# Attention and feed-forward kernel: q, k and next tokens transposed by DMA, and three PSUM banks in turn for maxima and transposed sums

### What is the reference?

```python
q = _rope(heads(x @ w_q.T)); k = _rope(heads(x @ w_k.T)); v = heads(x @ w_v.T)
scores = jnp.einsum('bhqd,bhkd->bhqk', q, k) * SCALE
scores = jnp.where(tok_mask, scores, -jnp.inf)      # causal, by blocks of 64 tokens
ctx = jnp.einsum('bhqk,bhkd->bhqd', softmax(scores), v)
x = layernorm(x + ctx @ w_o.T)
h = _silu(x @ w_gate) * (x @ w_up)
x = layernorm(x + sparsify_2to4(h) @ w_down)
```

### Which lines change?

The transposes of q and k rows, of the rows with their maxima (groups 1 to 3) and of the split tokens go from TensorE and a ScalarE copy to DMA transposes from SBUF to SBUF, all issued by SyncE in one order. Only the two transposes with maxima of group 0 stay on TensorE in each batch. The layout of qks changes so that a pair's rows of all tiles lie side by side. Maximum products of groups 1 to 3 and the transposed sums take the banks X0, X1 and C in turn, and each waits for the reader of the use three turns back. The first six maximum products of group 1 no longer come ahead of the steps; in the first 8 steps of group 0 there are three of them a step instead. VectorE's wait for three constants becomes one for five, with w_o and w_fd among them; the output stores stand in SyncE's order behind the transposes.

```diff
-AHEAD = 6
+AHEAD = 8
...
-        qks = sb("qks", [P, ST, NHG * 2 * HG, FW], F16)
+        qks_flat = sb("qks", [P, 2 * NHG * 2 * ST * 2 * FW], F16)
+        qks = qks_flat[:, :].rearrange("p (s g t h f) -> p s g t h f", s=2, g=NHG * 2, t=ST, h=2)
+        all_rows = qks_flat[:, :].rearrange("p (s r f) -> p s r f", s=2, f=FW)
...
-        T = C.bitcast(F16)
-        back = C.rearrange("p (t h d) -> p t h d", t=GT, h=HG)
         O = M
+        RING = (X[:, 0, :], X[:, 1, :], C)
...
         def max_jobs(g, s):
 
-            return (g + 1, AHEAD + 2 * s) if AHEAD + 2 * s < 2 * NX else (g + 2, AHEAD + 2 * s - 2 * NX)
-
-        def tile_banks(c, t):
-
-            return (S[0] if t % 2 else S[2]), (S[1][:, 0, 0:KD * P] if c == 0 else S[2][:, 1, D:D + KD * P]).bitcast(F16)
+            if g == 0 and s < AHEAD:
+                return ((1, 3 * s, 3 * s + 3),)
+            low = AHEAD + 2 * s
+            return ((g + 1, low, low + 2),) if low < 2 * NX else ((g + 2, low - 2 * NX, low - 2 * NX + 2),)
+
+        turns, jobs = {}, []
+        for g in range(NHG):
+            for s in range(STEPS):
+                jobs += [("max", of, m) for of, low, high in max_jobs(g, s) if of < NHG for m in range(low, high)]
+                if s == 1 and g > 0:
+                    jobs.append(("sum", g - 1, 1))
+                if s == 9:
+                    jobs.append(("sum", g, 0))
+        jobs.append(("sum", NHG - 1, 1))
+        for turn, job in enumerate(jobs):
+            turns[job] = turn
+
+        def max_bank(g, m):
+
+            return X[:, m % 2, :] if g == 0 else RING[turns["max", g, m] % 3]
+
+        def sum_bank(g, half):
+
+            return RING[turns["sum", g, half] % 3]
+
+        def ring_bank_read(b, turn):
+
+            if turn < 2:
+                return mx_ok, group(b, 0)(2 * NX, LEAD + 2 * NX - 1 + turn)
+            if turn == 2:
+                return f2_ok, 2 * b
+            kind, g, i = jobs[turn - 3]
+            if kind == "max":
+                return mx_ok, group(b, g)(2 * NX, LEAD + i + 1)
+            return cn_ok, group(b, g)(2, LEAD + i + 1)
+
...
-        def t_bank(g, pair, s):
-
-            if g == 0:
-                return halves(S[2])[1 - s]
-            return halves(S[1])[s] if (g, pair) == (1, 0) else T
-
-        def q_max_bank(g, pair):
-            return halves(S[1])[pair] if g == 0 else T
+        def q_max_bank(pair):
+            return halves(S[1])[pair]
...
+            def x_turned(c, t):
+                k = c * ST + t
+                wait(sync, xs_low, k + 1)
+                wait(sync, qkv_mm, k - 1)
+                sync.dma_start_transpose(xt[:, t % 2, :, :, :].rearrange("p a f c -> p (a f) c"),
+                                         xs[:, t % 2, :, :].rearrange("p a c -> p (a c)")).then_inc(xt_in[t % 2], 16)
+
+            def turned_rows(b, g, pair):
+
+                n = b * NHG + g
+                before = n - (3 if pair == 0 and g == 3 else 2)
+                if g == 0:
+                    wait(sync, sc_mm, STEPS * n)
+                elif g == 3 or (g, pair) == (2, 1):
+                    wait(sync, sc_mm, STEPS * (before + 1))
+                wait(sync, qk_in[pair], 32 * n)
+                for tiles, s in ((kT, 1), (qT, 0)):
+                    sync.dma_start_transpose(of_pair(tiles, g, pair).rearrange("p (t c) -> p t c", t=ST),
+                                             rows_of(g, s, pair)).then_inc(qk_in[pair], 16)
+
+            def q_max_turned(b, g, pair):
+                wait(sync, nm_ok, group(b, g)(2, LEAD + pair + 1))
+                q_max_landed(sync, b, g, pair, 1)
+                sync.dma_start_transpose(of_pair(qT, g, pair).rearrange("p (t c) -> p t c", t=ST),
+                                         rows_of(g, 0, pair)).then_inc(qmT, 16)
+
+            def stored(b):
                 for g in range(2):
                     wait(sync, ln_ok, LN["f", b, g] + 1)
                     first = b * ST + g * GT
                     sync.dma_start(io["out"][:, first:first + GT, :], rows(b, g)).then_inc(out_st, 16)
+
+            for b in range(NB):
+                for t in range(ST):
+                    x_turned(b, t)
+                wait(sync, ca_ok, (b + 1) * ST)
+                wait(sync, low_ok, (b + 1) * ST)
+                wait(sync, zeroed, b + 1)
+                if b == 0:
+                    sync.wait_ge(setup, 3)
+                    sync.wait_ge(ready, 2)
+                for pair in range(2):
+                    turned_rows(b, 0, pair)
+                wait(sync, hs_ok, 4 * b)
+                turned_rows(b, 1, 0)
+                turned_rows(b, 1, 1)
+                turned_rows(b, 2, 0)
+                for g in range(1, NHG):
+                    q_max_turned(b, g, 0)
+                    q_max_turned(b, g, 1)
+                    if g == 1:
+                        turned_rows(b, 2, 1)
+                        turned_rows(b, 3, 0)
+                    if g == 2:
+                        turned_rows(b, 3, 1)
+                if b > 0:
+                    stored(b - 1)
+            stored(NB - 1)
...
-            def qk_copied(b, g, pair, s):
-                wait(act, kq_mm, group(b, g)(4, 2 * pair + (1 - s) + 1))
-                dst = of_pair(qT if s == 0 else kT, g, pair)
-                act.activation(dst, t_bank(g, pair, s), ACT.Copy).then_inc(kq_ok, 1)
-
-            def q_max_copied(b, g, pair):
-                wait(act, tm_mm, group(b, g)(2, pair + 1))
-                act.activation(of_pair(qT, g, pair), q_max_bank(g, pair), ACT.Copy).then_inc(qm_ok, 1)
+                act.activation(part(t, 0, 2), by_head(ro[:, :, :], 0), ACT.Copy)
+                act.activation(part(t, 1, 1), by_head(ro[:, :, :], 1), ACT.Copy).then_inc(ca_ok, 1)
+
+            def q_max_copied(b, pair):
+                wait(act, tm_mm, 2 * b + pair + 1)
+                act.activation(of_pair(qT, 0, pair), q_max_bank(pair), ACT.Copy).then_inc(qm_ok, 1)
...
-            dve.wait_ge(consts, 16 * 3)
+            dve.wait_ge(consts, 16 * 5)
...
-            def x_transposed(c, t):
+            def qkv(c, t):
                 k = c * ST + t
-                wait(pe, xs_low, k + 1)
-                wait(pe, xt_ok, k)
-                if c > 0:
-                    wait(pe, qkv_ok, k)
+                xt_landed(pe, k)
+                wait(pe, qkv_ok, k - 1 if c == 0 else k)
                 if c > 0 and t == 0:
                     wait(pe, mx_ok, LEAD + c * NHG * 2 * NX)
-                for a in range(2):
-                    for f in range(KD):
-                        at = (a * KD + f) * P
-                        last = pe.transpose(tile_banks(c, t)[1][:, at:at + P], xs[:, t % 2, a, f * P:(f + 1) * P], ident_h[:, :])
-                last.then_inc(tx, 1)
-
-            def qkv(c, t):
-                k = c * ST + t
-                wait(pe, xt_ok, k + 1)
-                wait(pe, qkv_ok, k - 1 if c == 0 else k)
-                bank = tile_banks(c, t)[0] if c == 0 else S[2]
+                bank = tile_bank(c, t)
...
-            def rows_transposed(dst, g, pair, s, done):
+            def q_max_transposed(b, pair):
+                wait(pe, nm_ok, group(b, 0)(2, LEAD + pair + 1))
                 for t in range(ST):
-                    last = pe.transpose(dst[:, t * P:(t + 1) * P], rows_of(g, s, pair, t), ident_h[:, :])
-                last.then_inc(done, 1)
-
-            def qk_transposed(b, g, pair, s):
-                rows_transposed(t_bank(g, pair, s), g, pair, s, kq_mm)
-
-            def q_max_transposed(b, g, pair):
-                wait(pe, nm_ok, group(b, g)(2, LEAD + pair + 1))
-                rows_transposed(q_max_bank(g, pair), g, pair, 0, tm_mm)
-
-            def first_rows(c, pair):
-                if pair == 0:
-                    wait(pe, ca_ok, (c + 1) * ST)
-                    wait(pe, low_ok, (c + 1) * ST)
-                    wait(pe, zeroed, c + 1)
-                    wait(pe, qkv_ok, (c + 1) * ST)
-                for s in (1, 0):
-                    if pair == 1:
-                        wait(pe, kq_ok, group(c, 0)(4, 2 - s))
-                    qk_transposed(c, 0, pair, s)
+                    last = pe.transpose(q_max_bank(pair)[:, t * P:(t + 1) * P], rows_of(0, 0, pair)[:, t * P:(t + 1) * P], ident_h[:, :])
+                last.then_inc(tm_mm, 1)
 
             def for_maximum(b, g, m):
                 pair, k = divmod(m, NX)
                 head = 64 * (k % 2)
                 q = group(b, g)
                 if k == 0:
-                    wait(pe, kq_ok, q(4, 4 if g == 0 else 2 * pair + 2))
-                wait(pe, mx_ok, q(2 * NX, LEAD + m - 1))
+                    wait(pe, qk_in[pair], q(32, 32))
+                if (g, m) == (0, 0):
+                    wait(pe, qkv_ok, (b + 1) * ST)
+                if g == 0:
+                    wait(pe, mx_ok, q(2 * NX, LEAD + m - 1))
+                else:
+                    wait(pe, *ring_bank_read(b, turns["max", g, m]))
```

(116 more changed lines are left out.)

99 lines of the change are left out of this document (32 added, 67 removed).

### What does the profiler show before the change?

One profiled execution on the slowest core, in us unless ns is written; L12 is line 12 of the kernel. 1 busy time (PEld: TensorE's weight loads), 2 busy tenths in 40 slices (PEclk: granted clock), 3 DMA queues, 4 the chain that ended last, 5 costly groups with the idle time before them and its releaser, 6 DMA issues.

```text
span 1813.9 us, 27446 instructions
## 1 busy us (share of the span) xinstructions
PE 1541.0 (85%) x10490; PEld 877.8 (48%) x10491; DVE 1153.2 (64%) x2401; ACT 821.9 (45%) x1352; POOL 220.9 (12%) x236
## 2 busy tenths in 40 slices
PE   4999999869989973689888989788989788889796
PEld 2666666545568871233354534255433344433345
DVE  5666677545420145678568678678778578778475
ACT  5445555313112213347854157753177663167530
POOL 2343444302410001000000000100000100000000
PEclk8999999879998986669999989999989999989999
DMA  2001010024124402000000000000000000000000
GB/s 107 13 24 36 23 31 27 12 80 117 39 64 141 132 1 96 1 1 1 1 1 1 0 1 1 25 1 1 1 1 1 25 1 0 1 1 2 24 1 24
DMA packets 27153, 48.04 MB, mean 26 GB/s; under 512 B 7312, under 2 KB 16016, under 8 KB 26256
## 3 DMA queue, kind: packets, MB, share of 16 engines
q1 hardware_dynamic: 26464, 44.74, 7.6%
q0 software_dynamic: 576, 1.77, 0.3%
HBM read 37.59 MB, written 9.06 MB: 26 GB/s over the span
## 4 chain that ended last, share of the span: by engine, by line
issue 60%; POOL 2%; DVE 0%; POOLq 0%; DVEq 0%
POOL rs_sb L1340 1%; POOL ve_sb L1337 0%; POOL qks_sb L1355 0%; POOL v_sb L1354 0%; POOL qks_sb L1345 0%; DVE bn_sb L1545 0%; DVE x_sb_sb L1560 0%; POOLq L1159 0%; POOLq L66 0%; POOL qks_sb L1356 0%; DVE mv_sb L1551 0%; DVEq L1159 0%; POOL v_sb L1353 0%; DVE ident_h_sb L1742 0%; DVEq L66 0%
## 5 line engine op out<-in xcount | busy, mean ns | idle before, releaser
L1612 DVE TENSOR_REDUCE mx_sb<-s_ps 128x1 f32<-128x512 f32 (+1 forms) x512 | 313.1, 652 | 116.1 <-PE s_ps L1906 67.8
L1418 ACT ACTIVATE room_sb<-s_ps 128x1024 f32<-128x1024 f32 (+1 forms) x320 | 283.2, 948 | 24.0 <-PE s_ps L1930 22.9
L1903 PE MATMUL s_ps<-room_sb 48*128 48x512 f16 (+3 forms) x640 | 177.2, 345 | 37.8 <-DVE mx_sb L1607 18.7
L1930 PE MATMUL s_ps<-room_sb 51*128 51x128 f16 (+4 forms) x1152 | 145.9, 283 | 22.7 <-ACT room_sb L1418 15.1
L1950 PE MATMUL cm_ps<-room_sb,v_sb 128*32 128x512 f32 (+3 forms) x1536 | 162.8, 513 | 0.8 <-ACT room_sb L1424 0.8
L1903 PEld LDWEIGHTS s_ps<-room_sb 48*128 48x128 f16 x640 | 52.8, 95 | 208.8 <-DVE mx_sb L1612 124.9
L2072 PE MATMUL cm_ps<-w_fd_sb,room_sb 128*128 128x256 f32 x512 | 132.3, 407 | 14.7 <-DVE room_sb L1694 14.7
L1337 POOL TENSOR_TENSOR ve_sb<-mv_sb,eps_sb 128x4 f32<-128x4 f32 x24 | 5.0, 210 | 1086.2 <-DVE mv_sb L1551 1086.2
L396 DVE SCALAR_TENSOR_TENSOR x_sb_sb<-xp_sb,conv_w_sb,x_sb_sb 128x512 f32<-128x512 f32 x96 | 106.6, 1113 | 22.6 <-ACT x_sb_sb L319 20.5
L2072 PEld LDWEIGHTS cm_ps<-w_fd_sb,room_sb 128*128 128x128 f32 x512 | 97.8, 199 | 38.9 <-issue 14.1
L2059 PE MATMUL s_ps<-xbT_sb,w_fg_sb 128*128 128x512 f16 x384 | 100.9, 393 | 10.3 <-DVE ctok_sb L1660 8.7
(11 more groups left out here) (256 smaller groups left out, 3034.6 us busy)
## 6 DMA issues: line engine op xcount, KB each, us to landing
we_gu_sb<-we_gu SPq DMA_DIRECT2D x32, 352.0 KB
we_dn_sb<-we_dn SPq DMA_DIRECT2D x32, 176.0 KB
x_in_sb<-x SPq DMA_DIRECT2D x9, 512.0 KB, 3.5
rows<-x_sb_sb SPq DMA_DIRECT2D x8, 512.0 KB, 3.0
x_sb_sb<-rows SPq DMA_DIRECT2D x2, 2048.0 KB, 11.5
out<-x_sb_sb SPq DMA_DIRECT2D x8, 512.0 KB, 2.6
xp_sb<-w_in SPq DMA_DIRECT2D x1, 1024.0 KB, 7.9
x_sb_sb<-w_up SPq DMA_DIRECT2D x1, 1024.0 KB, 8.6
```

What stands on the lines that cost most here:

```text
L1418: act.activation(weights[(g * NU + u) % SLOTS_P][:, 2 * pair:2 * pair + 2, 0:width(u) * P], W[s % 2][:, :, 0:width(u) * P], ACT.Exp, scale ...
L1612: dve.tensor_reduce(mx[:, pair, k % 2, slot:slot + 1], X[:, k % 2, 0:count * P], AX.X, ALU.max, negate=True).then_inc(mx_ok, 1)
L1903: last = pe.matmul(X[:, k % 2, at * P:(at + plain) * P], query[head:head + NORM, i * P:(i + 1) * P], key[head:head + NORM, j * P:(j + plai ...
L1930: last = pe.matmul(W[s % 2][:, head, (at + low - i) * P:(at + high - i) * P], key[first:first + rows, j * P:(j + 1) * P], query[first:firs ...
```

### What were the times without the change?

| | before |
|---|---|
| median of 3 runs | 1810.37 us (1805.66 to 1812.74) |
| profiled execution, time / span | 1815.68 us / 1813.9 us |
| TensorE busy (matmul) | 1541.0 us, 85% |
| VectorE busy | 1153.2 us, 64% |
| ScalarE busy | 821.9 us, 45% |
| GpSimd busy | 220.9 us, 12% |
| mean granted TensorE clock | 0.922 |
| DMA | 48.04 MB, mean 26 GB/s |

### What happened to the run time?

Faster: a run takes 2.9% less time than it did.

| | before | changed |
|---|---|---|
| median of 4 runs | 1808.01 us (1804.88 to 1812.74) | 1754.56 us (1753.15 to 1756.01) |
| ratio | | 0.971, 95% interval 0.9687 to 0.9733 |
| profiled execution, time / span | 1815.68 / 1813.9 us | 1756.01 / 1754.2 us |
| TensorE busy (matmul) | 1541.0 us | 1483.2 us |
| VectorE busy | 1153.2 us | 1146.6 us |

The kernel is 53.5 us faster. Executions that took over 1.5% longer than the fastest one of their kernel are left out of every ratio. The time was forecast almost to the microsecond (1755 us), but the gain lies elsewhere than the forecast put it.

What follows compares the result with a forecast made beforehand. The prediction took TensorE as the tighter engine, with VectorE nearly full behind it. Of at most 85 us gain it counted about 60 and charged 5: 1810 - 60 + 5 = 1755 us, between 1705 and 1825 us.

Steps and rivals of the forecast that it cites:

- Transposes off TensorE: Attention heads: transposes of q, k and maxima leave TensorE, the tighter engine; 13.9 us a batch, about 56 us in four.
- The third bank: Maximum products: a maximum may run one bank further ahead; named without a size of its own.
- VectorE as the floor: Attention stage: work taken off TensorE counts only until VectorE's 33.6 us busy per 40 us is reached; TensorE has 37.2.
- The 4.3 us per 40 us: TensorE's reduction that brings it down to VectorE's level, given as grounds for counting about 60 of at most 85 us.
- Next tokens by DMA: Next tokens' transposes: 8.1 us busy behind 20.8 us idle, in all 29 us; some idle time returns before the projections.
- The charge at the start: Start of the attention part: VectorE now waits for all the weights, while busy only 21.8 of 40 us; 5 us charged.
- The price of a DMA transpose: 30 DMA transposes a batch at 3 us each fill 90 of some 280 us, most asked for well ahead.
- ScalarE's copies: ScalarE loses the copies out of PSUM; named without a size of its own.
- the total of 60 us less 5: Whole kernel: about 60 us counted of at most 85 us gain, less 5 us charged at the attention start.

### Why the total came out right and its parts did not

**The main cause.** The kernel fell from 1808.0 to 1754.6 us mainly because TensorE lost the transposes of q, k and maxima and, at once, the maximum products got a third bank. Neither did it alone. With the DMA transposes kept and the two old banks, the kernel took 1825.6 us, slower than before: TensorE then waited 75 us for VectorE's reductions, against 35 us before the change. With three banks kept and as many transposes put back on TensorE as dummy work, it took 1800.0 us. Only with both did groups 1 and 2 of the heads go from 239.5 to 213.5 us over the four batches. The smaller part is the tokens: with their transposes alone put back on TensorE the kernel took 1774.7 us, 20.1 us more. Both kernels above keep the tokens on DMA. The two prices, 45.4 us for the dummy transposes and 20.1 us for the tokens, come to more than the 53.5 us that were gained, so they do not simply add.

**Transposes off TensorE: right mechanism, incomplete.** The prediction took 56 us of transposes off TensorE and called TensorE the tighter engine, with VectorE next. In group 1 TensorE's busy time fell from 28.3 to 23.5 us and the group from 30.5 to 26.9 us. As many dummy transposes, put back into the changed kernel, cost 45.4 us; they stand behind the wait for a bank and cannot fill it, so this is rather the upper end of what the old ones cost. So it was TensorE's time that was bought, given three banks.

**The third bank: the step that was missed.** The prediction named it in half a sentence ("a maximum may run one bank further ahead") and gave it no term. Without it the same DMA transposes left the kernel some 70 us slower than with it. Some 15 us of that were a lower granted clock in group 2 of the heads: 34.6 us at 0.70 in three batches, 29.5 us at 0.94 in the first, against 25.5 to 26.7 us at 0.94 to 1.00 with three banks. At full clock in both, with reductions over half of the columns, a group of 26.1 us became one of 23.4 us by the third bank alone. The hint was in the trace of the kernel before: 35 us of TensorE's waits stood at maximum products and ended with a reduction, although VectorE was busy for only 25.5 of 30.5 us in the group. Neither engine was full; each waited for the other in turn. The third bank did not remove these waits (they come to 43.7 us in the changed kernel); it kept them from growing to 75 us when the transposes went.

**VectorE as the floor: half right.** The prediction expected work off TensorE to count only until TensorE is down at VectorE's busy time. The gain did end near there: VectorE is busy for 24.9 of 26.9 us in group 1 now. But TensorE, busy for 23.5 us, had no room below such a floor: 3.4 us of TensorE's work more made the group 3.4 us longer. And 9.4 us of VectorE's work less (15.5 us busy) made it 3.5 us shorter, with TensorE then busy for 22.3 of 23.4 us. A busy share of 92% beside one of 87% was no floor but two coupled engines: each one's added work counts. Halved reductions took the kernel to 1697.2 us. The 4.3 us per 40 us that the prediction names for this step stand in none of its rows: the two engines differ there by 3.7 us in the heads and by 4.6 us in the feed-forward.

**Next tokens by DMA: the price was booked at the wrong place.** The prediction counted 8.1 us of these transposes and some of the 20.8 us of idle time ahead of them in the feed-forward. The feed-forward stretches together moved by 1.3 us, and putting these transposes back on TensorE moved them by 2.2 us. The idle time was a wait for ScalarE's copy of v out of a bank; it went on to the projection behind (21.3 us in the part before, 14.9 us after). What this part did buy was in the opening of the attention part, where no other work fills the gaps: the projections of the first 8 tiles took 30.6 us instead of 41.6, and 41.5 us with the transposes put back. All in all it was worth 20.1 us; between the two profiled executions it was 16.7 us, 10.6 of them in the opening.

**The charge at the start: absent.** 5 us were charged for VectorE's wait for all weights. That wait stands between the split of the first two token tiles and the copy of the mask, and VectorE was not idle there in the changed kernel (start, length):

```profile
695.93 0.75 DVE L1638 TENSOR_TENSOR xs_sb<-x_sb_sb,xs_sb 128x256 f16<-128x256 f32 x2
696.60 0.75 DVE L1813 CAST qks_sb<-mask_sb 128x128 f16<-128x128 f32 x2
```

So the weights had landed by then.

**The price of a DMA transpose: right.** 3 us each were assumed; 256 KB landed in 3.3 us and 128 KB in 2.5 us (medians of 88 and 32). The waits for them within the heads came to 5.2 us.

**ScalarE's copies: right to give them no term.** 18 copies a batch put back on ScalarE, 75.4 us of its time, left the kernel at 1754.1 us. Nobody waited for them; in the kernel before TensorE waited 17.1 us for such copies, and what that cost by itself was not tried.

**What stays open.** From the last silu to the end of group 0 the changed kernel took 66.2, 60.0 and 64.2 us in batches 1, 2 and 3, at granted clocks of 0.74, 0.89 and 0.79, against 67.7, 66.2 and 69.2 us at 0.87, 0.90 and 0.85. These stretches gave 12.7 us and would have given more at the clock of before. What lowered the clock there was not isolated. Nor was the new order of the maximum products of group 1, which now come three a step in group 0 instead of six ahead of the steps; every kernel that was tried keeps it. Group 3 took 2.0 us more than before over the four batches, for a reason that was not looked for.

So it was luck that the total of 60 us less 5 came close to 53.5: its terms missed on both sides: too much for the feed-forward, nothing for the opening, a charge that did not come, and a gain in the heads that hung on a part of the change that had no term.

### What carries over to other kernels?

Before a filler is taken off the fuller engine, look at what it fills: if the next instruction waits for a buffer that another engine must free, the filler's time turns into a wait, and the buffer count has to grow with the same change. Two engines that are each busy for about nine tenths and hand banks to each other are coupled; test with dummy work on each rather than read a floor from the larger busy share. Idle time ahead of an instruction belongs to its releaser: if the next instruction of that engine needs the same releaser, removing the first moves the wait and saves nothing.

### What did the runs show of the hardware?

The DMA transposes between two places in SBUF kept the DMA engines busy at a rate well below that of the plain loads. In the opening, ten of them of 256 KB came one behind another (the DMA view of the changed kernel from 737 to 752 us; digits are the busy tenths of 40 slices, then GB/s in each, then the packets):

```profile
DMA  0005999999799979999997999089999998997999
GB/s 0 0 0 99 216 207 170 178 207 212 138 206 210 193 159 214 207 169 168 199 209 139 119 221 31 8 182 282 289 287 254 214 199 169 213 208 146 190 210 210
DMA packets 10405, 2.60 MB, mean 173 GB/s; under 512 B 10404, under 2 KB 10404, under 8 KB 10404
```

Nearly all of the 10,405 packets are under 512 bytes and the engines are nearly full at about 200 GB/s, while the weight loads at 690 us ran at 406 GB/s in their fullest slice (the same view from 690 to 760 us):

```profile
DMA  9000330030030300303021000004999999950000
GB/s 406 33 0 0 75 75 0 0 75 0 0 75 0 75 0 0 75 0 75 14 43 32 0 0 0 0 0 83 193 179 191 176 149 232 191 108 0 0 0 0
```

The Trainium skill, "Advanced Engine Details and Errata", section "X-Bar Transpose (TRN2)", says that transposing DMAs are as fast as regular ones, at an expected 350 to 400 GB/s per core; these transposes within SBUF stayed at half of that in most slices, with 289 GB/s in the best. SyncE took 13.8 us to issue these ten, which by itself allows no more than 190 GB/s, so the issue is a rival cause that was not tried. The rate cost little here: in the heads group 1 asks for only about six of them in 27 us, at a DMA share of 0.32, and in the opening the first maximum product came 12.2 us after the last projection, against 12.8 us in the kernel before.
